# Filling the attention stacks: by way of DRAM, or by small copies inside SBUF

## The chip, the cores and the metric

One Trainium2 chip, one core of it. The metric is the device time of one execution in microseconds. The engines named here are TensorE (matrix multiply, PE in the profile, its weight loads PEld), VectorE (DVE), ScalarE (ACT), GpSimd (POOL) and SyncE (SP), which in this kernel only issues DMA transfers and waits for semaphores. Every engine works through its own instructions strictly in order.

## The reference

The input is `x` (8 batches, 256 tokens, 512 columns) and a context of (8, 256, 128). All is float32.

```python
x = x + attention(layernorm(x), ctx, ctx)      # 32 query heads, 8 key/value heads, 16 wide
x = x + moe(layernorm(x))                      # 8 experts, top 2, hidden 352, and a shared one of 704

def attention(q, k, v):                        # no projections: heads are slices of the columns
    scores = einsum('bkgsd,bktd->bkgst', q, k) / sqrt(16)
    out = einsum('bkgst,bktd->bkgsd', softmax(scores), v)
```

## The kernel before

**Stages.** `attention` works through the 8 batches and also prepares the router; then `feed_forward` sorts the tokens by expert and runs the experts. Only attention is touched.

**The stacks.** A float32 product of queries and keys is computed from bfloat16 parts. Each query value is split into a high, a middle and a low part (`q_part`, 128 partitions x 2 buffers x 4 chunks of columns x 3 parts x 256 tokens), each key likewise (`k_part`, one buffer only). Six products of parts count; `Q_PART` and `K_PART` (line 57 and 58) name them. TensorE sums all six at once, because they are stacked on the contraction axis: `q_stack` and `k_stack` have 6 terms x 16 columns of a head = 96 rows on partitions (`ROWS`), then a buffer (2, by the batch's parity), the head (32 or 8) and the token. Two more rows of `q_stack` hold the negative row maximum of the scores in two parts, against ones in `k_stack`. A *half* is 4 key heads with their 16 query heads.

So the parts have a head's columns on 128 partitions, 8 heads to a chunk, while the stacks have all heads on the same 96 partitions. The data must change partition, and DMA does that.

**The way of the data.** ScalarE takes the high part out of PSUM (`query_high`, `key_high`), VectorE computes the remainder (`query_rest`, `key_rest`, lines 613 and 620), GpSimd splits it into the middle and low part (`split_queries`, `split_keys`, lines 383 to 404). SP then runs `write_parts` (lines 296 and 304): six transfers write the parts to the DRAM tensors `q_scr` and `k_scr`, parts that occur in several terms several times. After these have landed, `read_stack` (lines 319 and 321) reads, for each half, one transfer into `q_stack` and one into `k_stack`.

**The turns.** A turn `b` has 16 slots, two for each key head. In a slot TensorE computes the scores of batch `b` (`score`, line 908), the scores of batch `b+1` for its row maxima (`score_for_max`, line 895) and the weighted values of the slot before (`weigh`, line 921). ScalarE takes the exponentials (line 551), VectorE the row maxima (line 627). `JOBS` fixes the slots of smaller work: the queries of batch `b+2` are transposed and split at slots 1 and 3, its keys at slot 4, the maxima of the first half of `b+1` are turned to rows at slot 8 (`max_a`), those of the second half at slot 0 of the next turn (`max_b`). The first maxima, of batch 0, are taken ahead of the turns (line 632).

**SP's order in a turn** (`turn`): send the maxima of batch `b`, half 1 (`send_max`, line 327); load the context of `b+2`; write the parts of `b+2`; read the stack of `b+2`, half 0, once half 0 of batch `b` has been scored; send the maxima of `b+1`, half 0; read the stack of `b+2`, half 1, once the whole batch `b` has been scored. Turns 6 and 7 have no stacks to fill. The scores of a half wait for its maxima (`max_sent`), the scores for the maxima wait for the stack (`stack_ready`).

**When the parts' buffers come free.** `key_high` and `split_keys` of batch `b` wait until the parts of batch `b-1` have been written out (`parts_written`), the queries' functions until those of `b-2` have.

Of the kernel before, what the change touches and what calls it, by code (L numbers as in the profile page):

```python
# [8 lines left out]
P = 128  # L9
F32 = mybir.dt.float32  # L10
F32R = mybir.dt.float32r
BF16 = mybir.dt.bfloat16
# [13 lines left out]
EC = E // P  # L26
# [31 lines left out]
K_PART = (0, 0, 0, 1, 1, 2)  # L58
TERMS = len(Q_PART)

Q_RUNS = ((0, 3, 0, 1), (0, 2, 3, 1), (0, 1, 5, 1))
K_RUNS = ((0, 1, 0, 3), (1, 1, 3, 2), (2, 1, 5, 1))
ROWS = TERMS * D

ROWS_MAX = ROWS + 2

# [85 lines left out]
    return there[-1]  # L152


def attention(nc, x_res, ident, ident_bf, ln2, x, ctx512, q_scr, k_scr, xg, sh, sl, shared_src, gate_w, exps, zero, cleared):

# [7 lines left out]
    with ExitStack() as ctx:  # L164
# [76 lines left out]
        q_split = sem("q_split")  # L241
        k_split = sem("k_split")
        q_middle, k_middle = sem("q_middle"), sem("k_middle")
        parts_written = sem("parts_written")
        stack_ready = [sem(f"stack_ready{i}") for i in range(2)]
        v_ready = sem("v_ready")
        max_scored = sem("max_scored")
# [34 lines left out]
        @block.sync  # L282
        def _(sp):
            for b in range(2):
                sp.dma_start(x_res[:, ST * b:ST * b + ST, :], x_dram[b]).then_inc(x_first[b], 16)
                sp.dma_start(ctx_cur[:, b], ctx_dram[b]).then_inc(ctx_loaded[b], 16)
            for b in range(2, B):
                sp.dma_start(x_res[:, ST * b:ST * b + ST, :], x_dram[b]).then_inc(x_rest, 16)

            def write_parts(b, n):  # L290

                if n >= 1:
                    write_queries(b, n)
                sp.wait_ge(k_split, b + 1)
                for part, _, term, times in K_RUNS:
                    sp.dma_start(k_scr[bass.ds(b, 1)].rearrange("o p t s -> p (o t) s")[:, term:term + times],
                                 k_part[:, part:part + 1].to_broadcast([P, times, S])).then_inc(parts_written, 16)
                if n == 0:
                    write_queries(b, n)

            def write_queries(b, n):
                sp.wait_ge(q_split, 2 * b + 2)
                for part, n_parts, term, _ in Q_RUNS:
                    sp.dma_start(q_scr[bass.ds(b, 1)].rearrange("o (c p) t s -> p (o c) t s", p=P)[:, :, term:term + n_parts],
                                 q_part[:, n % 2, :, part:part + n_parts]).then_inc(parts_written, 16)

            def read_stack(b, n, half):

                free = 16 * (b - 2) + 8 * half + 8
                if n >= 2 and not isinstance(b, int):  # L310
                    free = sp.snap(free)
                if half == 0:
                    sp.wait_ge(parts_written, 96 * b + 96)
                if n >= 2:

                    sp.wait_ge(scored, free)
                heads = slice(half * HALF * G, (half + 1) * HALF * G)
                kvs = slice(half * HALF, (half + 1) * HALF)
                sp.dma_start(q_stack[0:ROWS, n % 2, heads, :],
                             q_scr[bass.ds(b, 1)].rearrange("o (h d) t s -> (d t) (o h) s", d=D)[:, heads]).then_inc(stack_ready[half], 16)  # L320
                sp.dma_start(k_stack[0:ROWS, n % 2, kvs, :],
                             k_scr[bass.ds(b, 1)].rearrange("o (h d) t s -> (d t) (o h) s", d=D)[:, kvs]).then_inc(stack_ready[half], 16)

            def send_max(b, n, half):

                sp.wait_ge(job_read["max_a" if half == 0 else "max_b"], b + 1)
                sp.dma_start(q_stack[ROWS:ROWS_MAX, n % 2, half * HALF * G:(half + 1) * HALF * G, :],
                             max_rows[:]).then_inc(max_sent[half], 16)

            for b in range(2):  # L330
                write_parts(b, b)
                for half in range(2):
                    read_stack(b, b, half)
                    if b == 1 and half == 0:
                        send_max(0, 0, 0)

            def turn(b, n):
                send_max(b, n, 1)
                if n + 2 < B:

                    sp.wait_ge(job_done["key"], b + 1)
                    sp.wait_ge(v_ready, b + 1)
                    sp.dma_start(ctx_cur[:, n % 2], ctx_dram[bass.ds(b + 2, 1)].rearrange("o p t e -> p (o t) e")).then_inc(ctx_loaded[n % 2], 16)
                    write_parts(b + 2, n + 2)
                    read_stack(b + 2, n + 2, 0)
                if n + 1 < B:
                    send_max(b + 1, n + 1, 0)
                if n + 2 < B:
                    read_stack(b + 2, n + 2, 1)

                if n == B - 1:
                    sp.wait_ge(weights_cleared, 1)
                    sp.dma_start(router_w[:, :, 0:NE], gate_w.rearrange("(c p) e -> p c e", p=P)).then_inc(router_loaded, 16)
                for part in CLEARED_IN.get(n, ()):
                    sp.dma_start(xg[part * ZERO_TILES * P:(part + 1) * ZERO_TILES * P, :].rearrange("(p t) (f e) -> p (t f) e", p=P, f=4),
                                 zero[:].unsqueeze(1).to_broadcast([P, 4 * ZERO_TILES, E // 4])).then_inc(cleared, 16)

            sp.wait_ge(zero_set, 1)
            each_batch(sp, turn)

        @block.gpsimd
        def _(pool):
# [14 lines left out]
            def split_queries(b, n, st):  # L377
                tokens = slice(st * P, (st + 1) * P)
                pool.wait_ge(job_read[f"query_{st}"], b + 1)
                if n >= 2:  # L380

                    pool.wait_ge(parts_written, 96 * b - 96)
                nc.gpsimd.tensor_tensor(q_part[:, n % 2, :, 1, tokens], q_rest[:], zero[:, 0:1].unsqueeze(2).to_broadcast([P, EC, P]), ALU.add).then_inc(q_middle, 1)
                pool.wait_ge(q_middle, 2 * b + st + 1)
                nc.gpsimd.tensor_tensor(q_part[:, n % 2, :, 2, tokens], q_rest[:], q_part[:, n % 2, :, 1, tokens], ALU.subtract).then_inc(q_split, 1)
# [12 lines left out]
            def split_keys(b, n):  # L398
                pool.wait_ge(job_read["key"], b + 1)
                if n >= 1:  # L400
                    pool.wait_ge(parts_written, 96 * b)
# [79 lines left out]
        def _(act):  # L481
            def query_high(b, n, st):
                act.wait_ge(job_done[f"query_{st}"], b + 1)
                if n >= 2:

                    act.wait_ge(parts_written, 96 * b - 96)
                nc.scalar.activation(q_part[:, n % 2, :, 0, st * P:(st + 1) * P], job_bank(f"query_{st}", n).rearrange("p (c s) -> p c s", s=P), ACT.Copy).then_inc(q_high[st], 1)

            def key_high(b, n):
                act.wait_ge(job_done["key"], b + 1)  # L490
                if n >= 1:
                    act.wait_ge(parts_written, 96 * b)
                nc.scalar.activation(k_part[:, 0], job_bank("key", n)[:, 0:S], ACT.Copy).then_inc(k_high, 1)

            def take_out(b, n, name):
# [74 lines left out]
        def _(dve):  # L570
# [171 lines left out]
            def router_copy(t):  # L742
                dve.wait_ge(token_turned, t + 1)
                if t == 0:

                    dve.wait_ge(parts_written, 96 * B)
                if t == GROUP:

                    dve.wait_ge(weights_split, SETS * PIECES)
# [18 lines left out]
            def router_beside(slot):  # L768
                early = NT - 2 * ST
                if slot == 0:  # L770
                    dve.wait_ge(parts_written, 96 * B)
# [71 lines left out]
        def _(pe):  # L843
# [41 lines left out]
            def score_for_max(b, n, k, st, pairs, tiling):  # L885

                if st == 0 and k % HALF == 0 and 0 in pairs:
                    pe.wait_ge(stack_ready[k // HALF], 32 * b + 32)
# [40 lines left out]
            pe.wait_ge(ones_set, 3)  # L929
            for k in range(KV):  # L930
                if k % HALF == 0:
                    pe.wait_ge(stack_ready[k // HALF], 32)
                for st in range(ST):


# [782 lines left out]


def build(nc, x, ctx512, gate_w, w_gate, w_up, w_down, sw_gate, sw_up, sw_down, out):  # L1720
    q_scr = nc.dram_tensor("q_scr", (B, E, TERMS, S), BF16, kind="Internal").ap()
    k_scr = nc.dram_tensor("k_scr", (B, KV * D, TERMS, S), BF16, kind="Internal").ap()
    xg = nc.dram_tensor("x_sorted", (SLOT_ROWS, E), F32, kind="Internal").ap()
    y = nc.dram_tensor("y_sorted", (SLOT_TILES * P, E), F32, kind="Internal").ap()
    with ExitStack() as ctx:
        def sb(name, shape, dt=F32):
# [10 lines left out]

        zero = sb("zero", [P, E // 4])
        cleared = ctx.enter_context(nc.semaphore("cleared"))
        attention(nc, x_res, ident, ident_bf, (mean2, rstd2), x, ctx512, q_scr, k_scr, xg, sh, sl, (sw_gate, sw_up, sw_down),  # L1740
                  gate_w, exps, zero, cleared)
        y_stored = [ctx.enter_context(nc.semaphore(f"y_stored{i}")) for i in range(2)]
        common = (x_res, ident, (mean2, rstd2), (sh, sl), slots, plan, ends, xg, y, y_stored, cleared)
# [24 lines left out]
```

## Time and profile before

| | us |
|---|---|
| median of 3 runs | 800.12 (799.83 to 800.41) |
| the profiled execution | 799.37 |
| its span, first to last instruction | 797.5 |
| TensorE matmul busy | 728.8 (91%) |
| VectorE busy | 456.0 (57%) |
| GpSimd busy | 341.4 (43%) |
| ScalarE busy | 293.4 (37%) |

The span is a little shorter than the execution, as the profile counts from the first to the last instruction. Busy shares are averages over both stages. SP has no busy time in the table, since issuing a DMA is not counted as work there; its issues stand in the timeline with their durations, which are the time SP is held by each, not the time of the transfer. "To landing" is the time from the issue to the completion of the transfer.

### The profile page before, as it was taken

The page shows a single profiled execution, that of the slowest core. Times are in us where ns is not written, and L with a number is a line of the kernel's source. Part 1 is how long each engine was busy: PE and PEld are TensorE (multiplying, and loading weights), DVE is VectorE, ACT ScalarE, POOL GpSimd, SP SyncE. Part 2 cuts the span into 40 slices and gives each one's busy share as a digit, 9 for nine tenths or more (in the row PEclk, how much of TensorE's full clock was granted, in tenths as well). Part 3 has the DMA queues.
Part 4 walks back from the last instruction along what each step waited for, and adds up shares of the span by engine and source line. Part 5 has one row for each costly group of instructions (what it writes and reads, how often), then busy time and mean ns, then how long its engine had stood idle before and what let it go on. Part 6 is the DMA issues. An engine that isn't in the chain of part 4 may idle for free. (4 is left out here: it accounts for less than half of the span.)

```text
span 797.5 us, 17708 instructions
## 1 busy us (share of the span) xinstructions
PE 728.8 (91%) x5932; PEld 576.4 (72%) x5933; DVE 456.0 (57%) x916; ACT 293.4 (37%) x462; POOL 341.4 (43%) x385
## 2 busy tenths in 40 slices
PE   1588999999899977999999999999999999799996
PEld 1244455555455446899999999999999998699995
DVE  6989888888799863744423333333333333245554
ACT  1626777777676732223212222222222222112120
POOL 4214636646497325524671366366172400222221
PEclk9999999999999988999999999999999999999999
DMA  8845556557979955722344667768386421234333
GB/s 308 217 102 151 156 111 164 149 106 192 286 200 269 262 161 182 218 79 115 162 142 140 185 208 237 227 187 268 97 253 204 142 77 40 80 108 127 121 119 107
DMA packets 115484, 132.75 MB, mean 166 GB/s; under 512 B 6032, under 2 KB 88464, under 8 KB 115440
## 3 DMA queue, kind: packets, MB, share of 16 engines
q1 hardware_dynamic: 90000, 72.12, 31.6%
q0 software_dynamic: 25440, 60.04, 24.6%
q8 instruction: 28, 0.46, 0.2%
q14 instruction: 16, 0.13, 0.1%
HBM read 82.85 MB, written 49.02 MB: 165 GB/s over the span
## 5 line engine op out<-in xcount | busy, mean ns | idle before, releaser
L627 DVE TENSOR_REDUCE maxes<-ps_max 128x2 f32<-128x512 f32 x224 | 148.2, 683 | 20.3 <-PE ps_max L895 18.4
L551 ACT ACTIVATE probs<-ps_score 128x1024 f32<-128x1024 f32 x128 | 131.0, 1025 | 54.8 <-PE ps_score L908 54.2
L1475 DVE TENSOR_TENSOR hiddena<-ps_ua,gateda 128x352 f32<-128x352 f32 x55 | 28.9, 525 | 173.4 <-ACT gateda L1432 173.3
L1071 POOL TENSOR_TENSOR w_lowa<-stagea,w_higha 128x704 fp32r<-128x704 f32 (+2 forms) x56 | 84.7, 1532 | 23.9 <-DMA w_higha<-in_L_ffn_w_gate_dram 23.4
L895 PE MATMUL ps_max<-k_stack,q_stack 96*32 96x256 bf16 (+1 forms) x1096 | 90.4, 276 | 2.4 <-DVE maxes L627 2.3
L1432 ACT ACTIVATE gateda<-ps_ga 128x352 f32<-128x352 f32 x55 | 25.6, 465 | 181.8 <-PE ps_ua L1608 181.8
L895 PEld LDWEIGHTS ps_max<-k_stack,q_stack 96*32 96x32 bf16 (+1 forms) x1096 | 42.5, 98 | 65.5 <-DVE maxes L627 27.1
L921 PE MATMUL ps_out<-probs,v_aug 128*32 128x256 f32 x1024 | 81.4, 390 | 7.5 <-ACT out_t L544 7.4
L908 PE MATMUL ps_score<-q_stack,k_stack 98*32 98x512 bf16 (+1 forms) x616 | 80.2, 387 | 1.4 <-DVE maxes L632 1.3
L1436 ACT ACTIVATE h_higha<-ps_ha 128x384 fp32r<-128x384 f32 x55 | 27.1, 492 | 102.2 <-PE ps_ha L1617 102.2
L1408 POOL DMA_INDIRECT y_inb<-y_sorted,slots x32 | 30.3, 948 | 74.1 <-DVE resultb L1513 68.6
L1608 PE MATMUL ps_ga<-w_higha,x_higha 128*128 x156 | 53.7, 344 | 0.0
L1626 PE MATMUL ps_ya<-w_higha,h_higha 128*128 (+1 forms) x117 | 49.7, 424 | 1.6 <-DVE h_lowa L1479 1.4
L1608 PE MATMUL ps_ua<-w_higha,x_higha 128*128 x156 | 50.3, 323 | 0.0
L1608 PE MATMUL ps_ga<-w_higha,x_lowa 128*128 x156 | 50.3, 322 | 0.0
L1608 PE MATMUL ps_ua<-w_higha,x_lowa 128*128 x156 | 50.3, 322 | 0.0
L1608 PE MATMUL ps_ga<-w_lowa,x_higha 128*128 x156 | 50.2, 322 | 0.0
L1608 PE MATMUL ps_ua<-w_lowa,x_higha 128*128 x156 | 50.0, 321 | 0.0
L1563 DVE COPY to_sorta<-ps_ya 128x512 f32<-128x512 f32 x39 | 27.0, 692 | 34.3 <-PE ps_ya L1626 34.3
L1626 PE MATMUL ps_ya<-w_higha,h_lowa 128*128 (+1 forms) x117 | 46.1, 394 | 0.0
L1626 PE MATMUL ps_ya<-w_lowa,h_higha 128*128 (+1 forms) x117 | 45.9, 393 | 0.0
L921 PEld LDWEIGHTS ps_out<-probs,v_aug 128*32 128x32 f32 x1024 | 25.0, 109 | 27.9 <-issue 16.7
(228 smaller groups left out, 1708.4 us busy)
## 6 DMA issues: line engine op xcount, KB each, us to landing
q_stack<-q_scr SPq DMA_DIRECT2D x16, 768.0 KB, 6.0
x_sorted<-zero SPq DMA_DIRECT2D x8, 1280.0 KB, 12.2
x_ina<-x_sorted SPq DMA_DIRECT2D x39, 256.0 KB, 2.8
y_sorted<-to_sorta SPq DMA_DIRECT2D x39, 256.0 KB, 2.1
q_scr<-q_part SPq DMA_DIRECT2D x8, 768.0 KB, 3.8
stagea<-in_L_ffn_w_gate_dram POOLq DMA_DIRECT2D x8, 704.0 KB, 4.9
stagea<-in_L_ffn_w_up_dram POOLq DMA_DIRECT2D x8, 704.0 KB, 5.2
w_higha<-in_L_ffn_w_gate_dram POOLq DMA_DIRECT2D x8, 704.0 KB, 5.8
```

The costliest lines, as they stand in the source:

```text
L551: nc.scalar.activation(probs[:, k % 2, tc], ps_score[:, tc], ACT.Exp, scale=SCALE).then_inc(exp_done, 1)
L627: nc.vector.tensor_reduce(maxes[:, k // HALF, st, h:h + 2], ps_max[:, pair], AX_X, ALU.max).then_inc(max_taken, 1)
L895: last = nc.tensor.matmul(ps_max[strip, pair, j], q_stack[0:ROWS, n % 2, G * k + 2 * pair + j, st * P + strip.start:st * P + strip.stop], ...
L908: last = nc.tensor.matmul(ps_score[strip, tc, 2 * pair:2 * pair + 2, :], k_stack[:, n % 2, k, tc * P + strip.start:tc * P + strip.stop], q ...
L921: last = nc.tensor.matmul(ps_out[32 * j:32 * j + 32, k % 2, :], v_aug[:, n % 2, tc, k, :], probs[:, k % 2, tc, j, :], start=(tc == 0), sto ...
L1071: last = self.nc.gpsimd.tensor_tensor(self.part(low, piece)[:, some], self.staged(k, piece)[:, some], self.part(high, piece)[:, some].bitc ...
L1408: pool.indirect_dma_start(out=y_in[:, par, j], out_offset=None, in_=y[:, :], in_offset=bass.IndirectOffsetOnAxis(ap=slots[:, j, t:t + 1], ...
L1436: nc.scalar.activation(h_high[:], ps_h[:], ACT.Copy).then_inc(h_high_ready, 1)
L1475: nc.vector.tensor_tensor(hidden[:, 0:HID], ps_u[:, 0:HID], gated[:], ALU.mult).then_inc(hidden_ready, 1)
L1563: nc.vector.tensor_copy(y_out[:, ni % 2], ps_y[:]).then_inc(y_read, 1)
L1608: last = nc.tensor.matmul(bank[:, 0:HID], x_part[:, c], w_part(P, cols), start=(c == 0 and k == 0), stop=(c == EC - 1 and k == 2))
L1626: last = nc.tensor.matmul(ps_y[:], h_part[0:rows, c], w_part(rows, cols), start=(first and c == 0 and k == 0), stop=(final and c == HC - 1 ...
```

## The change

The parts no longer go through DRAM. `write_parts`, `q_scr`, `k_scr` and the semaphore `parts_written` are gone. `read_stack` copies straight from `q_part` and `k_part` in SBUF to the stacks. The rows of a stack are now ordered by term first (`term * 16 + column`), so that one copy fills 16 rows: for each of the 6 terms in a half, 4 copies for the keys (one key head each, 16 partitions x 512 bytes) and 8 for the queries (one position of a head in a chunk each, 16 partitions x 2 chunks x 512 bytes). These are 72 a half, 144 a batch. Whoever waited for `parts_written` now waits for `stack_ready` of both halves.

```diff
+STACKED = 16 * TERMS * (HALF + P // D)
...
             def read_stack(b, n, half):
...
                 if half == 0:
-                    sp.wait_ge(parts_written, 96 * b + 96)
+                    sp.wait_ge(k_split, b + 1)
+                    sp.wait_ge(q_split, 2 * b + 2)
                 if n >= 2:
 
                     sp.wait_ge(scored, free)
-                heads = slice(half * HALF * G, (half + 1) * HALF * G)
-                kvs = slice(half * HALF, (half + 1) * HALF)
-                sp.dma_start(q_stack[0:ROWS, n % 2, heads, :],
-                             q_scr[bass.ds(b, 1)].rearrange("o (h d) t s -> (d t) (o h) s", d=D)[:, heads]).then_inc(stack_ready[half], 16)
-                sp.dma_start(k_stack[0:ROWS, n % 2, kvs, :],
-                             k_scr[bass.ds(b, 1)].rearrange("o (h d) t s -> (d t) (o h) s", d=D)[:, kvs]).then_inc(stack_ready[half], 16)
+                chunks = slice(half * EC // 2, (half + 1) * EC // 2)
+                first = half * HALF * G
+                for term in range(TERMS):
+                    rows = slice(term * D, (term + 1) * D)
+                    for kv in range(half * HALF, (half + 1) * HALF):
+                        sp.dma_start(k_stack[rows, n % 2, kv, :], k_part[kv * D:(kv + 1) * D, K_PART[term], :]).then_inc(stack_ready[half], 16)
+                    for h in range(P // D):
+                        sp.dma_start(q_stack[rows, n % 2, first + h:first + HALF * G:P // D, :],
+                                     q_part[h * D:(h + 1) * D, n % 2, chunks, Q_PART[term], :]).then_inc(stack_ready[half], 16)
...
             def key_high(b, n):
                 act.wait_ge(job_done["key"], b + 1)
                 if n >= 1:
-                    act.wait_ge(parts_written, 96 * b)
+                    for half in range(2):
+                        act.wait_ge(stack_ready[half], STACKED * b)
```

## Rows read from the trace of the kernel before

**Rows 1.** Windows: stretch, length, busy us (instructions) of PE, PEld, DVE, ACT, POOL; PEclk, DMA, GB/s.
```profile
297.00:797.00 500.00, 479.37 (x2797) 440.80 (x2796) 205.58 (x408) 109.87 (x207) 193.89 (x199) 0.99 0.48 152
```
**Rows 2.** Windows, the first of three turns and the sum of the three.
```profile
84.77:113.06 28.29, 27.24 (x382) 14.89 (x381) 24.66 (x46) 20.91 (x27) 15.62 (x20) 1.00 0.58 148
...
sum 85.31, PE 82.07 PEld 44.65 DVE 74.04 ACT 62.69 POOL 46.76; mean PE 27.36 PEld 14.88 DVE 24.68 ACT 20.90 POOL 15.59
```
**Rows 3.** Waits, 84 to 169 us: who waited for whom, us, times, longest.
```profile
DVE maxes L627 <- PE ps_max L895: 6.8, 22, 0.5
...
PE ps_out L921 <- ACT out_t L544: 2.8, 6, 0.6
```
**Rows 4.** Timeline of SP's queue, one turn: start, duration, line, transfer, count.
```profile
83.89 0.62 SPq L327 DMA_DIRECT2D q_stack<-max_rows  x1
...
92.82 2.23 SPq L304 DMA_DIRECT2D q_scr<-q_part  x3
95.32 3.37 SPq L296 DMA_DIRECT2D k_scr<-k_part  x3
...
108.63 0.34 SPq L319 DMA_DIRECT2D q_stack<-q_scr  x1
109.15 1.00 SPq L321 DMA_DIRECT2D k_stack<-k_scr  x1
```
**Rows 5.** SP's issues by line: count, duration ns min/median/max, first and last start.
```profile
L319 SPq DMA_DIRECT2D q_stack<-q_scr x16: 313/346/670, 21.4 to 226.8; - x16
...
L327 SPq DMA_DIRECT2D q_stack<-max_rows x16: 610/639/850, 43.1 to 259.7; - x16
...
L353 SPq DMA_DIRECT2D k_part<-in_L_ffn_gate_w_dram x1: 402/402/402, 260.5 to 260.5; - x1
...
L1327 SPq DMA_DIRECT2D out_dram<-resultb x16: 332/332/345, 701.5 to 794.9; - x16
```
**Rows 6.** DMA issues: size, median us from issue to landing where known.
```profile
q_stack<-q_scr SPq DMA_DIRECT2D x16, 768.0 KB, 6.0
...
out_dram<-resultb SPq DMA_DIRECT2D x16, 256.0 KB, 2.0
...
q_stack<-max_rows SPq DMA_DIRECT2D x16, 16.0 KB
...
k_part<-in_L_ffn_gate_w_dram SPq DMA_DIRECT2D x1, 16.0 KB, 2.3
```
**Rows 7.** Timeline of SP's queue, prologue.
```profile
2.87 4.48 SPq L288 DMA_DIRECT2D x_res<-in_x_dram  x6
11.86 1.51 SPq L296 DMA_DIRECT2D k_scr<-k_part  x3
15.34 2.08 SPq L304 DMA_DIRECT2D q_scr<-q_part  x3
21.37 0.35 SPq L319 DMA_DIRECT2D q_stack<-q_scr  x1
21.77 0.76 SPq L321 DMA_DIRECT2D k_stack<-k_scr  x1
```
**Rows 8.** DMA queue of SP: packets, MB, share of 16 engines' span.
```profile
q1 hardware_dynamic: 90000, 72.12, 31.6%
```
**Rows 9.** Timelines of ScalarE and TensorE: `key_high`, and the score of slot 7.
```profile
90.89 0.38 ACT L493 ACTIVATE k_part<-ps_job 128x256 bf16<-128x256 f32 x1 [0.50 <-PE ps_job L863]
...
94.12 0.60 PE L908 MATMUL ps_score<-q_stack,k_stack 98*128 98x512 bf16 x2
```
**Rows 10.** Timelines of VectorE and ScalarE, prologue.
```profile
9.90 0.42 DVE L620 TENSOR_TENSOR k_rest<-ps_job,k_part 128x256 f32<-128x256 f32 x1
...
22.29 0.38 ACT L493 ACTIVATE k_part<-ps_out 128x256 bf16<-128x256 f32 x1
...
30.78 9.40 DVE L632 TENSOR_REDUCE maxes<-ps_score 128x4 f32<-128x1024 f32 x8
```
**Rows 11.** Timeline of TensorE: the score of slot 8 of turn 6.
```profile
241.90 0.60 PE L908 MATMUL ps_score<-q_stack,k_stack 98*128 98x512 bf16 x2
```

More of the change, by code:

```diff
@@ L59 @@
 TERMS = len(Q_PART)
-Q_RUNS = ((0, 3, 0, 1), (0, 2, 3, 1), (0, 1, 5, 1))
-K_RUNS = ((0, 1, 0, 3), (1, 1, 3, 2), (2, 1, 5, 1))
 ROWS = TERMS * D
+STACKED = 16 * TERMS * (HALF + P // D)
 ROWS_MAX = ROWS + 2
@@ L152, in job_before, with attention @@
     return there[-1]
-def attention(nc, x_res, ident, ident_bf, ln2, x, ctx512, q_scr, k_scr, xg, sh, sl, shared_src, gate_w, exps, zero, cleared):
+def attention(nc, x_res, ident, ident_bf, ln2, x, ctx512, xg, sh, sl, shared_src, gate_w, exps, zero, cleared):
     mean2, rstd2 = ln2
@@ L243, in attention @@
         q_middle, k_middle = sem("q_middle"), sem("k_middle")
-        parts_written = sem("parts_written")
         stack_ready = [sem(f"stack_ready{i}") for i in range(2)]
@@ L288, in _ @@
                 sp.dma_start(x_res[:, ST * b:ST * b + ST, :], x_dram[b]).then_inc(x_rest, 16)
[L290 to L305, printed above, removed]
             def read_stack(b, n, half):
@@ L330, in _ @@
             for b in range(2):
-                write_parts(b, b)
                 for half in range(2):
@@ L343, in turn @@
                     sp.dma_start(ctx_cur[:, n % 2], ctx_dram[bass.ds(b + 2, 1)].rearrange("o p t e -> p (o t) e")).then_inc(ctx_loaded[n % 2], 16)
-                    write_parts(b + 2, n + 2)
                     read_stack(b + 2, n + 2, 0)
@@ L380, in split_queries @@
                 if n >= 2:
-                    pool.wait_ge(parts_written, 96 * b - 96)
+                    for half in range(2):
+                        pool.wait_ge(stack_ready[half], STACKED * b - STACKED)
                 nc.gpsimd.tensor_tensor(q_part[:, n % 2, :, 1, tokens], q_rest[:], zero[:, 0:1].unsqueeze(2).to_broadcast([P, EC, P]), ALU.add).then_inc(q_middle, 1)
@@ L400, in split_keys @@
                 if n >= 1:
-                    pool.wait_ge(parts_written, 96 * b)
+                    for half in range(2):
+                        pool.wait_ge(stack_ready[half], STACKED * b)
                 nc.gpsimd.tensor_tensor(k_part[:, 1], k_rest[:], zero[:, 0:1].to_broadcast([P, S]), ALU.add).then_inc(k_middle, 1)
@@ L484, in query_high @@
                 if n >= 2:
-                    act.wait_ge(parts_written, 96 * b - 96)
+                    for half in range(2):
+                        act.wait_ge(stack_ready[half], STACKED * b - STACKED)
                 nc.scalar.activation(q_part[:, n % 2, :, 0, st * P:(st + 1) * P], job_bank(f"query_{st}", n).rearrange("p (c s) -> p c s", s=P), ACT.Copy).then_inc(q_high[st], 1)
@@ L491, in key_high @@
                 if n >= 1:
-                    act.wait_ge(parts_written, 96 * b)
+                    for half in range(2):
+                        act.wait_ge(stack_ready[half], STACKED * b)
                 nc.scalar.activation(k_part[:, 0], job_bank("key", n)[:, 0:S], ACT.Copy).then_inc(k_high, 1)
@@ L744, in router_copy @@
                 if t == 0:
-                    dve.wait_ge(parts_written, 96 * B)
+                    dve.wait_ge(stack_ready[0], STACKED * B)
+                    dve.wait_ge(stack_ready[1], STACKED * B)
                 if t == GROUP:
@@ L770, in router_beside @@
                 if slot == 0:
-                    dve.wait_ge(parts_written, 96 * B)
+                    dve.wait_ge(stack_ready[0], STACKED * B)
+                    dve.wait_ge(stack_ready[1], STACKED * B)
                     nc.vector.memset(router_w, 0.0).then_inc(weights_cleared, 1)
@@ L887, in score_for_max @@
                 if st == 0 and k % HALF == 0 and 0 in pairs:
-                    pe.wait_ge(stack_ready[k // HALF], 32 * b + 32)
+                    pe.wait_ge(stack_ready[k // HALF], STACKED * b + STACKED)
                 for pair in pairs:
@@ L931, in _ @@
                 if k % HALF == 0:
-                    pe.wait_ge(stack_ready[k // HALF], 32)
+                    pe.wait_ge(stack_ready[k // HALF], STACKED)
                 for st in range(ST):
@@ L1720, in build @@
 def build(nc, x, ctx512, gate_w, w_gate, w_up, w_down, sw_gate, sw_up, sw_down, out):
-    q_scr = nc.dram_tensor("q_scr", (B, E, TERMS, S), BF16, kind="Internal").ap()
-    k_scr = nc.dram_tensor("k_scr", (B, KV * D, TERMS, S), BF16, kind="Internal").ap()
     xg = nc.dram_tensor("x_sorted", (SLOT_ROWS, E), F32, kind="Internal").ap()
@@ L1739, in build @@
         cleared = ctx.enter_context(nc.semaphore("cleared"))
-        attention(nc, x_res, ident, ident_bf, (mean2, rstd2), x, ctx512, q_scr, k_scr, xg, sh, sl, (sw_gate, sw_up, sw_down),
+        attention(nc, x_res, ident, ident_bf, (mean2, rstd2), x, ctx512, xg, sh, sl, (sw_gate, sw_up, sw_down),
                   gate_w, exps, zero, cleared)
```

## The prediction

> **What bounds the kernel now.** I read the page's table of engines first, then the 40 slices, the windows, the waits, and last the timeline of SP's queue, because the change lives there.
>
> The kernel has two stages: attention to about 297 us, the feed-forward after it [rows 1]. One turn of attention (one batch) lasts 28.3 us: TensorE is busy for 27.2 us of it, VectorE for 24.7 us, and on average 58% of the DMA engines' time is used [rows 2]. Over three turns TensorE's longest wait is 0.6 us and VectorE waits 6.8 us in all [rows 3]. So TensorE with VectorE close behind sets the pace, and the route through DRAM, late as its steps are, is covered: in the turn that begins at about 83 us SP issues ten transfers for the next-but-one batch and two of the maxima, and stands waiting for most of the time [rows 4]. TensorE's busy share in attention leaves nothing that a faster filling of the stacks could win beyond the prologue.
>
> **What the change removes.** Per batch it removes three writes of query parts, three of key parts and four reads of stacks. In the quoted turn SP's three query issues take 2.23 us, the key issues 3.37, and a pair of reads 0.34 + 1.00, twice [rows 4]: 8.3 us, all beside compute. It also removes the landing of the parts before a stack is read. A batch's stacks are 6 terms x 16 rows x 40 heads = 3840 pieces of 512 bytes; these were written and then read, and are now moved once. This frees DMA engines, on which nothing in attention waits.
>
> **What it adds.** It adds 144 issues a batch to SP's queue, 1152 in all: 48 key transfers (16 partitions of one run of 512 bytes, 8 KB) and 96 query transfers (16 partitions of two runs, 16 KB). The price of one is the duration of the issue on SP, not its bytes. The rows show that the issue does not shrink with the transfer: one of 768 KB has a median of 0.346 us, a store of 256 KB 0.332, and the router's load of 16 KB 0.402; the least is 0.313 [rows 5, 6]. Between two issues in a row lies some 0.045 us more (0.35 from 21.37, the next at 21.77) [rows 7].
>
> No row shows a transfer of this size between tiles of SBUF at 16 partitions, so I bound it. From below: 0.313 + 0.045 = 0.358 us. From above: the maxima's transfer, also from SBUF to SBUF and also 16 KB, takes 0.64 us [rows 5, 6], so 0.685. (In the trains of before an issue comes to over 1 us, as the three of 3.37; but there 3840 pieces queue within 6 us, while here a transfer brings 16 or 32.) I take the lower family. A key transfer has one run a partition like the store of `out` (0.333): 0.378 with the gap. A query transfer has two runs a partition; its relatives are the stack reads (0.346) and the router's load (0.40), I take 0.36, nearer to the 16 that agree than to the one: 0.405 with the gap. The maxima's transfer differs from all of these in that one side has 2 partitions and the other 32, so I charge its surplus to that shape. Mean: (48 x 0.378 + 96 x 0.405) / 144 = 0.396 us, which is 57.0 us a batch and 28.5 us a half. I call this mean c.
>
> The Trainium skill, page "DMA: Bandwidth & Descriptors", section "Why a DMA increments its semaphore by 16 and not by 1", says that the number of DMA engines of a copy is the largest number up to 16 that divides the slowest dimension of both sides, and that the sequencer itself writes what is missing of 16. The maxima's copy would use 2 engines and both new kinds 16, so the surplus would not be theirs; by that the sum stays at c = 0.396, and charged to SBUF on both sides it would be c = 0.685. No row of before separates the two.
>
> Could the DMA engines be slower than the issue? The hardware queue's 90000 packets took 31.6% of 16 engines x 797.5 us, 45 ns each [rows 8]. A transfer brings one or two to each engine, 0.09 us at most against 0.40 us. The issue bounds.
>
> 57.0 us of issue against a turn of 28.3 us cannot be hidden. SP becomes the bound of attention, and what remains is to find where its train still pauses.
>
> **The pause in each turn.** `k_part` has one buffer. ScalarE's `key_high` of batch b now waits until the stacks of batch b-1 have landed wholly, its last transfer included, and ScalarE runs in order: the exponentials of slots 5 onwards are queued behind it, TensorE's scores wait for these, VectorE stands in `key_rest`. Before, the condition was met long ago (ScalarE waited 0.5 us there, for the transposes) [rows 9]. Let the last issue of batch b+2 end at time t, in turn b+1, half 0. Landing takes 2.1 us (the store of `out` takes 2.0, the router's load 2.3) [rows 6]. Then two chains run, and SP's next train waits for both. The keys' chain: 0.38 of `key_high`, then from the start of `k_rest` to SP's issue 1.96 us (9.90 to 11.86) [rows 7, 10], 2.3 in all. The scores' chain: SP also waits until half 0 of the turn is scored; between the start of `key_high` and the end of the score of slot 7 lie 90.89 to 94.72, 3.8 us [rows 9]. The longer counts: the pause is 2.1 + 3.8, and with it goes the issue of the other maxima (half 1), which falls inside. With small gaps between waits I say 6.0. Outside it stands one maxima issue between the halves, 0.69. So a turn lasts 57.0 + 6.7 = 63.7 us instead of 28.3.
>
> In that turn TensorE and VectorE idle half the time, so the issue's cover is none at all: each 0.01 us on c is 1.44 us a turn, 11.5 us in the whole.
>
> **The prologue.** SP starts the first stack when the queries of batch 0 are split, at 15.3 [rows 7]. Its 144 transfers end at 72.3. `key_high` of batch 1 now waits for their landing, 74.4 (it ran at 22.3 [rows 10]). Keys split 2.3 later: SP goes on at 76.7, half 0 of batch 1 until 105.2, one maxima issue, half 1 until 134.4. VectorE, blocked behind `key_rest` of batch 1, begins the first maxima at about 77.6 instead of 30.8 [rows 10], and the first 12 us of them are done before 105: no term of the sum.
>
> **The sum.** Six more trains follow (batches 2 to 7): 134.4 + 6 x 63.7 = 516.6 us for the last issue. Behind it in the queue stands `send_max` of turn 6, half 1, without which slot 8 of turn 6 cannot be scored: 516.6 + 0.6 + 2.0 = 519.2. That score started at 241.9 in the profile of before [rows 11]. From there on nothing of the change is left (turns 6 and 7 fill no stacks), so the rest moves as a block: + 277.3 us. The profiled execution took 799.37 us, its span 797.5, the remaining 1.9 lying outside; with 277.3 it is 1076.7, and against the median of 800.12, 0.75 above it, 1077.4. As a formula of c: about 621 + 1152 c.
>
> The weight splitting of GpSimd in turns 5 to 7 and the clearing of `x_sorted` move with the turns; in longer turns they are hidden better, and I give them nothing: at worst all their present waits inside attention, some 3 us, would be won. Longer idleness may lower TensorE's granted clock, which is 1.00 in the turns now [rows 2]: half-speed work in the pause would add 1 or 2 us a turn, some 10 in all.
>
> **The rivals.**
> (a) *The issue between two SBUF tiles is dear.* At the maxima's price for the query transfers alone, c = (48 x 0.378 + 96 x 0.685) / 144 = 0.583 and the time 1293; for all, c = 0.685 and 1410. For it: the only SBUF-to-SBUF row costs 0.64 each of 16 times, also after idleness. Against it: its unlike sides. Chance 0.22.
> (b) *The queue fills.* Small transfers could be paced by their completion instead of the issue. For it: the six loads at 2.87 take 4.48 us, 0.75 each, so issues do stretch with much in flight [rows 7]. Against it: those carry 512 KB each, these 8 or 16. If only two transfers of 2.0 us could be in flight, c = 1.0 and the time 1773. Chance 0.04. The same skill page, section "Rules for kernel authors", tells to coalesce many small transfers since under 64 KB one pays mostly overhead; here that speaks against the change, and the form it takes in these rows is the issue time.
> (c) *The small issue is cheaper than any row* (c from 0.15 to 0.35): from the old pace, some 800 us, to 1024. Against it: no issue of SP's rows lies under 0.313. Chance 0.10.
> (d) *The train hides: not slower.* One mechanism in one place: if SP's issue time went with the bytes, 16 KB would cost a sixteenth of the 0.332 of `out`'s 256 KB, 0.02 us, plus the gap of 0.045: 9.5 us a batch, and the pause fits into the turn. It decides at 144 c + 6.7 < 28.3, so c < 0.15. The stacks would be ready earlier than through DRAM, but VectorE's first maxima start at 30.8 when VectorE is free, not when the stack is, so the time would be 799 to 801. Against it: the 16 KB load at 0.40. Chance 0.02.
>
> **How the numbers follow.** Forecast, c from 0.36 to 0.45, 1036 to 1140 us: chance 0.62. With (a) 0.22, (b) 0.04, (c) 0.10 and (d) 0.02 that is one. The range of 1005 to 1320 holds the forecast, most of (a), and the top of (c), about 0.83. A change of 0.2% is what the measurement can tell from none. Slower: all but (d) and the lowest edge of (c), 0.97; within 0.2%: 0.02; faster: 0.01.
>
> **What would show it.** SP's rows of the stack transfers: 1152 issues, mean 0.33 to 0.37 us, one after another for 57 us a batch; turns of 64 us in the timeline; `key_high` on ScalarE waiting for a stack transfer up to 20 us a turn; the score of slot 8 of turn 6 near 519 us; the hardware queue's packets down by the 30720 pieces of 512 bytes that are moved once instead of twice; the feed-forward unchanged at 500 us. Wrong in its base would be the forecast if issues took over 0.45 us or grew along a train (a, b), or if SP still stood waiting for most of a turn (d).

## The result: 1399.5 us instead of 800.3, and the profile after

| | before | after |
|---|---|---|
| median, us | 800.26 (799.83 to 800.92) | 1399.49 (1396.35 to 1400.42), 4 runs |
| ratio | | 1.748 (95%: 1.745 to 1.751) |
| span of the profiled execution | 797.5 | 1397.3 |
| TensorE busy in the last 500 us of the span | 479.4 | 478.9 |

The forecast was 1077 us with a range of 1005 to 1320, and the time lies outside it. The direction, the place and the main mechanism were as forecast. The price of an issue and the length of the pause in each turn were not.

The windows of the changed kernel (stretch, length, busy us and instructions of PE, PEld, DVE, ACT and POOL, granted clock, DMA share, GB/s): three turns of attention, and the last 500 us.

```profile
311.18:415.97 104.79, 31.49 (x380) 16.26 (x380) 25.25 (x45) 21.08 (x27) 15.72 (x20) 0.65 0.09 21
415.97:525.39 109.42, 31.77 (x380) 16.58 (x380) 25.27 (x45) 21.13 (x27) 15.66 (x20) 0.64 0.08 20
525.39:628.90 103.51, 33.98 (x380) 17.25 (x380) 25.27 (x45) 21.09 (x27) 15.68 (x20) 0.63 0.09 21
...
897.00:1397.00 500.00, 478.94 (x2797) 440.77 (x2796) 205.97 (x408) 109.83 (x207) 193.93 (x199) 0.99 0.48 152
```

A turn takes 104 to 109 us against 28.3 [rows 2]; VectorE, ScalarE and GpSimd do the same work in it as before. The DMA engines are used to 9% (58% before): they stand idle while SP issues. The last row covers the last 500 us of the span, as [rows 1] does before: it holds the same number of instructions on every engine, and their busy times agree within 0.5 us.

SP's queue in the timeline of the changed kernel (start, duration, line, transfer, count), from the end of one train to the beginning of the next:

```profile
302.04 2.49 SPq L305 DMA_DIRECT2D k_stack<-k_part  x4
304.57 5.10 SPq L307 DMA_DIRECT2D q_stack<-q_part  x8
309.91 0.66 SPq L313 DMA_DIRECT2D q_stack<-max_rows  x1
311.18 0.42 SPq L328 DMA_DIRECT2D ctx_cur<-in_ctx_dram  x1
320.15 2.49 SPq L305 DMA_DIRECT2D k_stack<-k_part  x4
322.68 5.72 SPq L307 DMA_DIRECT2D q_stack<-q_part  x8
```

Each group of 4 + 8 copies takes 7.67 us, 0.64 us a copy with the gap, and repeats 12 times a batch. Before, SP's issues of a batch, with the maxima and the context, took about 10 us [rows 4]. By line (count, duration in ns min/median/max), and the queue's packets, MB and share of 16 engines:

```profile
L305 SPq DMA_DIRECT2D k_stack<-k_part x384: 515/589/1677, 15.4 to 831.6; - x192
L307 SPq DMA_DIRECT2D q_stack<-q_part x768: 585/593/1714, 18.0 to 836.7; - x192
...
q1 hardware_dynamic: 88720, 56.46, 13.9%
```

An issue takes 0.59 us, beside 0.35 for the stack reads and 0.64 for the maxima of before [rows 5]. The bytes fell from 72 to 56 MB, but the packets only by 1280 [rows 8]. The writes to DRAM that are gone were 18,432 packets by the kernel's own runs, since up to three neighbouring parts of a query went as one packet of 1536 bytes. In their place come 1072 more transfers, and the packets under 512 bytes rose from 6032 to 23184, which is 16 for each of these. So 18,432 packets went and 17,152 came.

In the waits of the changed kernel (us in total, times, longest), the other engines stand behind transfers of SP that are queued behind copies of the train:

```profile
PE ps_score L898 <- DMA q_stack<-max_rows: 272.4, 8, 36.2
PE ps_job L853 <- DMA ctx_cur<-in_ctx_dram: 228.0, 7, 40.9
...
ACT k_part L481 <- DMA q_stack<-q_part: 86.7, 1, 86.7
```

The first is TensorE waiting for maxima, in most turns those of half 0, whose transfer stands in the middle of the train. The prediction counted its issue, 0.69 us, but did not name the wait; SP goes on issuing meanwhile. The second, the key transposes waiting for the context, stands nowhere in the prediction. The third is `key_high` waiting for the stack, forecast at up to 20 us a turn. It shows itself only once, in the prologue; later it is covered by the second.

### The profile page after: what moved, and what is told of

Same layout as the page of the kernel before. It is cut to its first block and busy times, and to the rows that moved or that the text cites. A ratio compares the mean times of both kernels' runs of the same rounds, so it can differ in the third digit from the quotient of the medians.

```text
span 1397.3 us, 18715 instructions
## 1 busy us (share of the span) xinstructions
PE 761.0 (54%) x5932; PEld 587.1 (42%) x5933; DVE 455.3 (33%) x916; ACT 294.7 (21%) x462; POOL 341.8 (24%) x385
## 2 busy tenths in 40 slices
DMA packets 114215, 117.18 MB, mean 84 GB/s; under 512 B 23184, under 2 KB 87184, under 8 KB 114160
## 5 line engine op out<-in xcount | busy, mean ns | idle before, releaser
L898 PE MATMUL ps_score<-q_stack,k_stack 98*32 98x512 bf16 (+1 forms) x616 | 92.5, 443 | 272.4 <-DMA q_stack<-max_rows 272.4
L898 PEld LDWEIGHTS ps_score<-q_stack,k_stack 98*32 98x32 bf16 (+1 forms) x616 | 26.9, 106 | 282.1 <-issue 177.5
L853 PE MATMUL ps_job<-ident,ctx_cur 128*128 128x128 f32 x14 | 4.7, 440 | 228.0 <-DMA ctx_cur<-in_ctx_dram 228.0
L885 PE MATMUL ps_max<-k_stack,q_stack 96*32 96x256 bf16 (+1 forms) x1096 | 101.5, 306 | 0.6 <-DVE maxes L615 0.6
L911 PE MATMUL ps_out<-probs,v_aug 128*32 128x256 f32 x1024 | 91.7, 434 | 6.4 <-ACT out_t L532 6.3
L368 POOL TENSOR_TENSOR q_part<-q_rest,zero 128x512 bf16<-128x512 f32 x14 | 14.5, 1038 | 284.8 <-DVE q_rest L601 158.0
L885 PEld LDWEIGHTS ps_max<-k_stack,q_stack 96*32 96x32 bf16 (+1 forms) x1096 | 47.6, 108 | 79.0 <-issue 34.9
L388 POOL TENSOR_TENSOR k_part<-k_rest,zero 128x256 bf16<-128x256 f32 x8 | 5.1, 640 | 302.9 <-DVE k_rest L608 302.9
L608 DVE TENSOR_TENSOR k_rest<-ps_job,k_part 128x256 f32<-128x256 f32 x7 | 3.0, 424 | 223.5 <-ACT k_part L481 223.5
L932 PE MATMUL ps_score<-k_stack,q_stack 96*128 96x256 bf16 x64 | 16.3, 413 | 90.3 <-DVE maxes L620 48.7
```

The costliest lines, as they stand in the source:

```text
L885: last = nc.tensor.matmul(ps_max[strip, pair, j], q_stack[0:ROWS, n % 2, G * k + 2 * pair + j, st * P + strip.start:st * P + strip.stop], ...
L898: last = nc.tensor.matmul(ps_score[strip, tc, 2 * pair:2 * pair + 2, :], k_stack[:, n % 2, k, tc * P + strip.start:tc * P + strip.stop], q ...
L911: last = nc.tensor.matmul(ps_out[32 * j:32 * j + 32, k % 2, :], v_aug[:, n % 2, tc, k, :], probs[:, k % 2, tc, j, :], start=(tc == 0), sto ...
L932: last = nc.tensor.matmul(ps_score[:, st, j], q_stack[0:ROWS, 0, G * k + j, st * P:(st + 1) * P], k_stack[0:ROWS, 0, k, :], start=True, st ...
```

## The experiments

**1. What makes an issue dear? Trains of copies alone.**

```diff
+            for n in some:
+                for dst, s in copies(n):
+                    eng.dma_start(dst, s).then_inc(done, 16)
+                    total += 16
+                eng.wait_ge(done, total)
```

`copies(n)` gives 12 copies of one form, to different places; after each form the engine waits until all have landed.

> This kernel holds none of the computation: only trains of copies on SyncE's queue, 12 of each form, with a wait for completion between trains, then one train on SyncE beside one on ScalarE. Theory A (the issue costs the double where both sides are in SBUF, whatever the shape): 16 partitions SBUF to SBUF 0.59 us an issue, the same from DRAM 0.33 to 0.40, 128 partitions SBUF to SBUF about 0.6, 128 from DRAM 0.33; SBUF to DRAM 0.33. Theory B (few partitions are dear, whatever the memory): 16 partitions 0.59 from either, 128 partitions 0.33 from either. Theory C (the queue of transfers in flight paces the issue): the first two or three of each train 0.33, the later ones 0.59, and SyncE and ScalarE together no faster than one alone, so 1.2 us each instead of 0.59.

Its timeline of SP and of ScalarE's queue (a tile's name gives source and destination, `s` for SBUF and `d` for DRAM; the number of partitions is left out in it, `16x` stands for two runs a partition):

```profile
77.37 7.54 SPq L66 DMA_DIRECT2D t_s_to_s<-src  x12
95.03 5.43 SPq L66 DMA_DIRECT2D t_d_to_s<-dr  x12
101.79 7.54 SPq L66 DMA_DIRECT2D t_d16x_to_s16x<-dr  x12
...
110.74 7.64 SPq L66 DMA_DIRECT2D t_s_to_s<-src  x12
119.74 5.56 SPq L66 DMA_DIRECT2D t_d_to_s<-dr  x12
...
166.54 5.41 SPq L77 DMA_DIRECT2D dr_out<-src  x12
...
174.34 7.49 SPq L66 DMA_DIRECT2D t_sp_beside<-src  x12
...
174.34 7.84 ACTq L66 DMA_DIRECT2D t_act_s<-src  x12
```

The first two rows are 16 partitions: 0.63 us a copy (gap included) inside SBUF, 0.45 from DRAM. The rows at 110.74 and 119.74 are 128 partitions: 0.64 and 0.46. SBUF to DRAM costs 0.45. So between 16 and 128 partitions the number makes next to no difference and the pair of memories makes much: B falls. The last two rows are SP and ScalarE issuing at the same moment: each keeps almost its own pace, two copies every 0.64 us. The DMA engines could take twice the copies, so C, as it was stated, falls too. A limit that each queue has for itself on its transfers in flight could still pace both; the copies issued alone in experiment 2 bear on that. What A missed: from DRAM a train costs 0.42 an issue, where it had 0.33 to 0.40 with 16 partitions and 0.33 with 128. And one copy from DRAM cost 0.59 as well (the row at 101.79), the one with two runs a partition, of which the source's 32 runs happened to lie at one even distance, so that its pattern is 32 rows where the destination's is 16 x 2. That asked for a second run.

**2. The shapes of the two sides, few partitions, and issues alone.**

The same loop, with other forms.

> Again only trains of copies on SyncE's queue. The first such run gave 0.42 us an issue in a train for one side in DRAM, 0.59 for both in SBUF at any number of partitions, but also 0.59 for a copy from DRAM whose 16 rows of two runs ran together into 32 rows on the source's side. Theory A2 (two surcharges that do not add: both sides in SBUF, or sides of unlike shape): a (16 x 2 from DRAM, shapes alike) 0.42, b (the same, source runs together to 32) 0.59, c (SBUF to DRAM, alike) 0.42, d (DRAM to DRAM) 0.42 or less; f, h, j (8, 4, 1 partitions, both in SBUF) 0.59 and more, e, g, i (from DRAM) 0.42 falling to 0.25 with fewer DMA engines; k (512 KB, both in SBUF) 0.6 for the first ones. Theory B2 (two runs a partition are dear whatever the shapes): a and b both 0.59. Issued alone, with a wait for the landing before the next: l (SBUF to SBUF) 0.52 to 0.59, m (from DRAM) 0.34; by a theory that the train itself is what makes the issue dear both would be near 0.3.

By tile (count, duration ns min/median/max):

```profile
L74 SPq DMA_DIRECT2D t_a_d16x<-dr x12: 323/423/425, 55.4 to 60.4; - x12
L74 SPq DMA_DIRECT2D t_b_d_s16x<-dr x12: 584/592/686, 62.1 to 69.1; - x12
...
L74 SPq DMA_DIRECT2D dr_out<-dr x12: 527/589/592, 77.9 to 84.8; - x12
...
L74 SPq DMA_DIRECT2D t_i_d<-dr x12: 221/248/250, 115.2 to 118.3; - x12
L74 SPq DMA_DIRECT2D t_j_s<-src x12: 570/589/591, 119.5 to 126.5; - x12
...
L74 SPq DMA_DIRECT2D t_l_s_alone<-src x12: 507/507/556, 135.0 to 153.6; - x12
L74 SPq DMA_DIRECT2D t_m_d_alone<-dr x12: 302/303/341, 155.3 to 172.1; - x12
```

Shapes alike, two runs a partition, from DRAM: 0.42 (a). The source run together: 0.59 (b). B2 falls, and the price of unlike shapes is real. DRAM to DRAM costs 0.59 too, which A2 had at 0.42 or less: dear is a copy with both sides in the same kind of memory, not SBUF as such. With one partition the copy from DRAM falls to 0.25, the one inside SBUF stays at 0.59 (i, j). Four copies of 512 KB inside SBUF (k) took 0.55 to 1.22 us each. The last two rows have a wait for the landing after every copy: alone, an issue costs 0.51 inside SBUF and 0.30 from DRAM, so 0.08 and 0.12 less than in a train, and both a little below what A2 expected. With nothing in flight the copy inside SBUF is still dearer by 0.20, so the queue's own transfers in flight cannot be what makes it dear. That the shapes count is an inference from two forms from DRAM: b, where the source's runs lie at one even distance, and in experiment 1 the maxima's form, 32 partitions against 2, which took 0.59 from DRAM as well.

**3. The whole kernel with the same 144 copies from DRAM.**

```diff
+                if half == 0:
+                    sp.dma_start(k_scr[n % 2:n % 2 + 1].rearrange("o p t s -> p (o t) s"), k_part[:]).then_inc(parts_written, 16)
+                    sp.dma_start(q_scr[n % 2:n % 2 + 1].rearrange("o (c p) t s -> p (o c) t s", p=P), q_part[:, n % 2]).then_inc(parts_written, 16)
+                    sp.wait_ge(parts_written, 32 * b + 32)
...
-                        sp.dma_start(k_stack[rows, n % 2, kv, :], k_part[kv * D:(kv + 1) * D, K_PART[term], :])...
+                        sp.dma_start(k_stack[rows, n % 2, kv, :], k_scr[n % 2:n % 2 + 1]...[kv * D:(kv + 1) * D, K_PART[term], :])...
...
```

> The changed kernel, but the same 144 copies a batch take their source from DRAM, where two further transfers put the parts once (not repeated). Waits as in the changed kernel, plus one for these two to land, some 5 us a batch. Theory A (both sides in SBUF): an issue falls from 0.59 to 0.33 to 0.40, so 1152 x 0.2 to 0.26 = 230 to 300 us less and 8 x 5 = 40 more: 1140 to 1210 us. Theory B (few partitions): the issue stays 0.59, 1440 us. Theory C (queue): landing from DRAM is slower, so above 1440.

1229.4 us (ratio 1.538, 1.535 to 1.540). SP's issues and its wait for the parts in this kernel:

```profile
L309 SPq DMA_DIRECT2D k_stack<-k_scr x384: 312/420/1597, 19.5 to 662.3; - x192
L312 SPq DMA_DIRECT2D q_stack<-q_scr x768: 315/423/1770, 21.4 to 666.0; - x192
...
SPq L309 <- DMA q_scr<-q_part: 28.2, 8, 5.0
```

The issue fell to 0.42 and took 170 us with it, although two transfers and their landing (28 us in all) came on top. B and C (1440 and more) fall in the whole kernel also. A had 1140 to 1210, again because it took 0.33 to 0.40.

**4. Each query copy cut in two.**

```diff
-                        sp.dma_start(q_stack[rows, n % 2, first + h:first + HALF * G:P // D, :],
-                                     q_part[h * D:(h + 1) * D, n % 2, chunks, Q_PART[term], :])...
+                        for c in range(half * EC // 2, (half + 1) * EC // 2):
+                            sp.dma_start(q_stack[rows, n % 2, c * (P // D) + h, :],
+                                         q_part[h * D:(h + 1) * D, n % 2, c, Q_PART[term], :])...
```

> The changed kernel with each query copy cut into its two runs: 240 copies a batch instead of 144, the same bytes and the same pieces of 512 bytes. If the count of issues sets the time, 768 x (0.59 + 0.045) = 488 us more, 1887 us. If bytes or pieces do, 1399.

1876.2 us in one run. 768 more issues made 477 us more at the same bytes, where 0.59 + 0.045 us each would be 488. The count of issues sets the time.

**5. The context loaded ahead of the train.**

```diff
+                if n + 3 < B:
+                    load_context(b + 1, n + 1)      # its two waits and the dma_start, moved
                 if n + 2 < B:
                     read_stack(b + 2, n + 2, 1)
```

> The changed kernel, but the context of batch b+2 is loaded half a turn earlier, ahead of the train of half 1. My theory of the pause of 10 us between two trains: of it the context's load queued behind the train is the part I had not seen, since TensorE's transposes of the keys wait for it until 3.7 us after the train, where the stack's landing alone takes 1.8. Expected: pause shorter by 1.9 us in six turns, 12 us in all, 1387 us, and TensorE no longer waits for the context. Rival (the stack's landing, or key_high's wait for it, ends last anyway): no change, 1399.

1384.2 us (ratio 1.730, 1.727 to 1.733): 15 us less than the changed kernel, so the context's load behind the train did cost time. SP's queue at the same place of this kernel, and the wait of `key_high`:

```profile
311.17 0.66 SPq L313 DMA_DIRECT2D q_stack<-max_rows  x1
317.50 2.49 SPq L305 DMA_DIRECT2D k_stack<-k_part  x4
...
ACT k_part L487 <- DMA q_stack<-q_part: 260.7, 6, 86.7
```

The next train begins 6.3 us after the start of the maxima's issue, where it was 10.2. Counted as the prediction counts it, from the end of the last copy's issue, the pause is 6.6 us instead of 10.5, and `key_high` now waits for the stack in the five turns behind the first, some 35 us each where up to 20 were forecast. The 6.6 is near the forecast's 6.0, but by two errors that nearly cancel: the stack landed 1.3 us after the last issue (forecast 2.1), and from `key_high` to the end of the score of slot 7 it took 5.2 us (forecast 3.8). Over the six turns the pauses give back 21 us, nothing in the first of them, whose context is still late; some 5 us go into the context's issue between the halves and a slightly longer train.

**6. Two buffers for the key parts, the context still late.**

```diff
                 act.wait_ge(job_done["key"], b + 1)
-                if n >= 1:
+                if n >= 2:
                     for half in range(2):
-                        act.wait_ge(stack_ready[half], STACKED * b)
-                nc.scalar.activation(k_part[:, 0], ...
+                        act.wait_ge(stack_ready[n % 2][half], ready(b - 2, n))
+                nc.scalar.activation(k_parts[n % 2][:, 0], ...
...
```

The second buffer lies in the staging tile of the shared weights, whose first load moves behind it; the semaphores are counted for even and odd batches apart.

> The changed kernel with two buffers for the key parts, but the context still loaded behind the train. If the load of the context (3.7 us after the train) ends last in the pause, as I hold, key_high's freed wait gives nothing in the turns: only the first train's pause of 6.6 us goes, 1393 us. By the recorded prediction, which had key_high's wait end last, the pause of 10 would fall to that of the maxima and context alone, some 8 us in each of six turns less: 1345.

1394.9 us (ratio 1.744, 1.740 to 1.748), beside 1393 and 1345; the interval overlaps that of the changed kernel. SP's queue shows where the little comes from: the pause in the prologue fell from 3.9 to 0.1 us, the six in the turns together from 62.9 to 62.0. In the changed kernel the context ends last, and lifting `key_high`'s wait alone gives next to nothing in the turns.

**7. Both.**

> As the kernel with the context early, and the key parts have two buffers, so that key_high waits for the stack of two batches before. My theory: with both, nothing in a turn waits for the end of the train, SyncE issues without a break but for the maxima, and a turn is 144 x 0.64 + 0.7 + 0.7 + 0.5 = 94 us instead of 105.3. With the first batches as well: 1399 - 6 x 10.5 - 5 = 1331 us. Rival (the pause is the wait for the scores, which needs the maxima sent at the train's end): half of it stays, about 1370.

1357.8 us (ratio 1.699, 1.696 to 1.701): 42 us less than the changed kernel, where 5 and 6 alone gave 15 and some 5, so the two waits lay side by side and each covered the other. SP's queue in this kernel:

```profile
306.78 0.66 SPq L318 DMA_DIRECT2D q_stack<-max_rows  x1
308.11 2.49 SPq L310 DMA_DIRECT2D k_stack<-k_part  x4
...
315.80 3.42 SPq L310 DMA_DIRECT2D k_stack<-k_part  x4
319.26 5.10 SPq L312 DMA_DIRECT2D q_stack<-q_part  x8
324.40 3.93 SPq L310 DMA_DIRECT2D k_stack<-k_part  x4
...
405.46 0.68 SPq L318 DMA_DIRECT2D q_stack<-max_rows  x1
```

At this place the pause is gone, 1.3 us from the maxima to the next train, as expected. But the whole is 27 us more than the 1331 that were expected. Most of it, 18 us, is pause that remained, which the expectation took for nothing: 8.5 us in the first turn, where SP waits 7.1 us for scores, 5.1 us in the fourth, where SP branches back to the start of its loop, and 1.0 to 1.6 in the others. Some 3 us are the context's issue and the gaps between the halves, 1 is the prologue, which gave 3.8 and not 5, and 2 a longer train; the last 3 us are not accounted for.

The quoted turn is 98.7 us and not 94 also because a few issues take 1 to 2 us instead of 0.59 (the groups of 3.42 and 3.93 where 2.49 is the rule). This is so in both kernels: each has 14 issues of over 0.8 us, 11 us more in the changed kernel than at 0.59, 12 here. The changed kernel's trace shows what they coincide with. One of its issues, and the queue q8 in the window from 326.5 to 329 us (transfers, MB, share):

```profile
327.21 1.19 SPq L307 DMA_DIRECT2D q_stack<-q_part  x1
...
q8 instruction: 1, 0.02, 2.5%
```

While SP works through the copies, q8, one of the two queues that the profile calls `instruction`, has 15 transfers. Fourteen begin within 0.4 us of one of the 14 long issues, and the fifteenth, at 213 us, falls into a pause of SP. The trains alone of experiments 1 and 2 have no transfer of q8, and there no copy of 8 KB took over 0.83 us. So the long issues go with the transfers of that queue; by what way the one delays the other, no run here shows.

## Why the prediction was wrong, step by step

**What bounds the kernel, and what the change removes: right for the time, wrong in the packets.** SP's issues bound attention, nothing was gained from the removed transfers, and the feed-forward moved as a block. The packets fell by 1280, not by 30720: the prediction took the writes to be as many pieces as the reads, 3840 a batch where they were 2304, and left out the small packets at the end of each transfer.

**The price of an issue: the step that failed.** The prediction had c = 0.396 us, and the copies took 0.64 with the gap, 0.65 with the long ones of experiment 7: the durations add up to 229.9 us on line 305 and 468.0 on line 307, with 1152 x 0.045 of gaps, over 1152. This alone is 293 us of the 322.5 by which the span (1397.3, forecast 1074.8) was missed. The prediction named issues of over 0.45 us as the sign that it would be wrong in its base, and they took 0.59. The price had two errors in one:

- The only row of before with both sides in SBUF, the maxima's 0.64 [rows 5], was set aside in favour of sixteen cheaper ones, and its surplus charged to its 2 and 32 partitions. The runs show that either cause alone gives 0.59 in a train: both sides in SBUF (0.59), or unlike shapes (0.59 from DRAM). The maxima's form has both and its median is 0.65 in a train; they hardly add. So its surplus was as much a property of SBUF to SBUF as of the shape, and the change moved 1152 copies into that class. The prediction also leaned on the Trainium skill, page "DMA: Bandwidth & Descriptors", section "Why a DMA increments its semaphore by 16 and not by 1", by which the sequencer itself writes what is missing of 16 when a copy runs on fewer engines. That this costs anything, no run here shows: from DRAM, copies of 8 and of 1 partition were issued in 0.30 and 0.25 us, less than the 0.42 of 16 partitions.
- The rows of 0.33 and 0.35 were of issues that stand alone, or first in a pair. In a train even the kind I compared with costs 0.42. With the right class of price for DRAM (0.42 + 0.045, 0.476 with the long issues) the formula 621 + 1152 c gives 1169; with 35 us for the two extra transfers and their landing, and 22 by which the pauses are longer, it is 1226, where experiment 3 measured 1229. So the formula itself holds.

**Rival (a)** was what happened: at the maxima's price for all copies it said 1410, 0.8% from the measured time. That it came so near is partly luck: its c of 0.685 is 40 us too much in the whole, and the pauses and the end, 29 us too little, take most of that back. Its chance was 0.22, and the range cut it off at 1320, as it was counted in only for the query copies. **Rival (b)**, the full queue, is refuted by two queues issuing side by side at almost undiminished pace, by DMA engines used to 9%, and, for a limit within one queue, by the copy that costs 0.51 inside SBUF with nothing in flight. **(c)** and **(d)** are refuted by the 0.59.

**The pause in each turn: right in its kind, short by 4.5 us.** From the end of the last copy to the next train it is 10.5 us in the quoted turn, and 62.9 in the six turns together, where 6 x 6.0 = 36 were forecast: 27 us of the miss. Two terms of its sum were short. From the last copy to `key_high` it took 4.4 us, forecast 2.1: missed was that the load of the context also stands behind the train in SP's queue, and that TensorE's key transposes, at the same slot 4, wait for it (experiment 5: without it 3.9 us less). And from `key_high` to the end of the score of slot 7 it took 6.0, forecast 3.8: that is TensorE's clock. The prediction had named 1 or 2 us a turn for it and left it out of the sum. After standing idle for 36 us TensorE ran the score of slot 5 at about half the pace (start, duration; then two windows as above, with the granted clock third from the end):

```profile
313.38 0.69 PE L853 MATMUL ps_job<-ident,ctx_cur 128*128 128x128 f32 x2 [36.33 <-DMA ctx_cur<-in_ctx_dram]
313.86 1.06 PE L898 MATMUL ps_score<-q_stack,k_stack 98*128 98x512 bf16 x2
314.11 0.38 ACT L481 ACTIVATE k_part<-ps_job 128x256 bf16<-128x256 f32 x1 [37.05 <-PE ps_job L853]
...
318.86 0.39 PE L885 MATMUL ps_max<-k_stack,q_stack 96*128 96x256 bf16 x2
319.08 0.60 PE L864 MATMUL ps_job<-ident,out_t 128*128 128x128 f32 x4
319.52 0.60 PE L898 MATMUL ps_score<-q_stack,k_stack 98*128 98x512 bf16 x2
...
313.38:318.86 5.48, 5.48 (x47) 2.51 (x47) 2.50 (x4) 3.03 (x4) 3.56 (x5) 0.50 0.01 1
318.86:321.90 3.04, 3.04 (x30) 1.94 (x27) 2.01 (x4) 1.48 (x3) 2.56 (x4) 1.00 0.01 3
```

The same pair of matmuls takes 1.06 us at 313.86 and 0.60 at 319.52; the latter is the duration of before [rows 9]. These are the two levels: 1.2 GHz (granted 0.50) in the 5.5 us after the idle time, 2.4 GHz (1.00) behind them. The pauses differ from turn to turn, from 8.7 to 14.3 us. In the longest, SP issued nothing from 520.5 to 523.2 us, where it branches back to the start of its loop.

**The prologue: right.** Key copies went on 3.9 us after the first stack's train (forecast 4.4), VectorE's first maxima waited behind `key_rest` as described; they began at 111.1 us instead of 77.6, because the first train ended 35 us later, at 107.8 instead of 72.3.

**The end of the sum: right.** The maxima of turn 6, half 1, were issued at 837.36 directly behind the last copy, and slot 8 was scored 2.3 us later (forecast 2.6):

```profile
837.36 6.89 SPq L313 DMA_DIRECT2D q_stack<-max_rows  x2
...
839.65 1.03 PE L898 MATMUL ps_score<-q_stack,k_stack 98*128 98x512 bf16 x2 [30.93 <-DMA q_stack<-max_rows]
```

That is 597.7 us behind the same score of before [rows 11], and the end 599.8. The 2.1 between them fell behind that score, which again starts at the lower clock, 1.03 us for the pair. Price 293, pauses 27, end 2 and some 0.5 for the rest (the maxima between the halves and the prologue) make up the 322.5.

## What to carry to other kernels

Count the DMA issues a queue must make in one period of the loop and multiply by their price in a train before thinking of bytes: 144 copies of 8 to 16 KB cost 92 us of one queue, while six writes and four reads of the same data by way of DRAM cost 8 to 9. When the one row of the same kind stands against many of a neighbouring kind, price by its kind and keep the range around it, until something in the trace explains it away. And when an order-bound queue becomes the bound, list every transfer that stands behind the train, also those that the change doesn't touch, and who needs each.

## What the runs showed of the hardware

- The issue of a copy of 8 to 64 KB in a train takes 0.42 us between SBUF and DRAM (from DRAM at 16 and 128 partitions, to DRAM at 16), and 0.59 us where both sides are in SBUF or both in DRAM, and from DRAM in the two forms whose sides have unlike shapes. Partitions from 16 to 128 make no difference to it (0.59 and 0.60 inside SBUF).
- Alone, it takes 0.30 and 0.51 us.
- With few partitions the issue from DRAM gets cheaper, 0.30 us with 8 and 0.25 with 1; inside SBUF it does not, 0.63 with 8 and 0.59 with 1.
- Issues in a train that took 1 to 2 us instead of 0.59 began, all 14 in the changed kernel, within 0.4 us of a transfer of the instruction queue q8.
- TensorE, idle for 36 us, worked at a granted clock of 0.50 for 5.5 us before it had 1.00.
- SP and ScalarE issuing at once keep 0.59 and 0.61 us each.
- Why copies inside one kind of memory are dearer, no run here shows.
